# A degree histogram from threshold columns written by ScalarE, in place of one-hot compares on VectorE

### What is the reference?

```python
h   = relu(layernorm(x) @ Wp.T + bp)
agg = segment_sum(edge_weight[:, None] * (h ** 2)[src], dst, num_segments=N) ** 0.5
x   = x + h @ W1.T + b1 + agg @ W2.T + b2          # GNN layer
...
hh    = (layernorm(x) @ W_gat).reshape(M, HEADS, NUM_EXPERTS)
e     = leaky_relu(a_src[src] + a_dst[dst])         # per edge of edge_index, plus loops
alpha = softmax of e over the edges of one dst      # segment_max, segment_sum
agg   = segment_sum(hh[src] * alpha, dst)
gate  = softmax of the top two of the layernormed scores
out   = x + sum over experts of gate * (gelu(x @ W1[e] + b1[e]) @ W2[e] + b2[e])
```

### Which lines change?

The histogram's two factors are no longer one-hot. ScalarE writes, for each of 8 chunks of 128 columns, sign(value + 0.5 - v) for 128 thresholds v of the low 7 bits and 50 thresholds of the high bits, 178 activations per chunk, into the memory of x (`big_x`), which has only one buffer for a chunk. TensorE multiplies them in 16 pieces of 64 matmuls; a piece reads, per matmul, one column of every threshold. Differences of neighbouring rows (a matmul with `apart_lo`) and columns then give the counts. As the chunks overwrite x, SyncE loads x again when the last piece is done, and the bias is added after that. In the plan, `marks` follows the last sort stage, the pieces go to the steps 9, 10, 17, 18 and so on to 65 and 66, and `cum` and the seven bias items follow, one per step.

```diff
-HIST_CH = 16
+HT = 128
+NHT = FC // HT
+NHI = NT + 1
+HPIECE = 2
+HIST_AT = 9
+HIST_EVERY = 8
...
+        ge_lo = carve(big_x, 0, P * HT // 2).bitcast(BF16).rearrange("p (c t) -> p c t", t=HT)
+        ge_hi = carve(big_x, P * HT // 2, NHI * HT // 2).bitcast(BF16).rearrange("p (c t) -> p c t", t=HT)
...
+            sp.wait_ge(hist_mm, NHT * HPIECE)
+            for g in range(NG):
+                sp.dma_start(x_all[:, g * GT:(g + 1) * GT, :],
+                             x[g * GN:(g + 1) * GN, :].rearrange("(t p) d -> p t d", p=P)).then_inc(x_again, 16)
...
+            def thresholds(c):
+                cols = bass.ds(c * HT, HT)
+                for v in range(P):
+                    nc.scalar.activation(ge_lo[:, v, :], lo_bf[:, cols], ACT.Sign, bias=below[:, v:v + 1])
+                for v in range(NHI):
+                    op = nc.scalar.activation(ge_hi[:, v, :], hi_bf[:, cols], ACT.Sign, bias=below[:, v:v + 1])
+                op.then_inc(hist_rdy, 1)
+            act.wait_ge(half_rdy, 1)
+            act.wait_ge(ln_xn, NG)
+            thresholds(0)
+            with act.Fori(1, NHT) as c:
+                act.wait_ge(hist_mm, HPIECE * c)
+                thresholds(c)
...
             def histogram(c):
-                pe.wait_ge(hist_rdy, c + 1)
-                for t in range(HIST_CH):
-                    mm = nc.tensor.matmul(ps[:, 4, 0:64], oh_lo[:, c % 2, t, :], oh_hi[:, c % 2, t, :],
-                                          start=(c == 0 and t == 0), stop=(c == FC // HIST_CH - 1 and t == HIST_CH - 1))
+                if c % HPIECE == 0:
+                    pe.wait_ge(hist_rdy, c // HPIECE + 1)
+                else:
+                    pe.wait_ge(hist_mm, c)
+                n = HT // HPIECE
+                for t in range((c % HPIECE) * n, (c % HPIECE + 1) * n):
+                    mm = nc.tensor.matmul(ps[:, 4, 0:NHI], ge_lo[:, :, t], ge_hi[:, :, t],
+                                          start=(c == 0 and t == 0), stop=(c == NHT * HPIECE - 1 and t == HT - 1))
                 mm.then_inc(hist_mm, 1)
...
-            def histogram(c):
-                if c >= 2:
-                    dve.wait_ge(hist_mm, c - 1)
-                cols = slice(c * HIST_CH, (c + 1) * HIST_CH)
-                V.tensor_tensor(oh_lo[:, c % 2], bc(iota_bf[:, :].unsqueeze(1), [P, HIST_CH, P]),
-                                bc(lo_bf[:, cols].unsqueeze(2), [P, HIST_CH, P]), ALU.is_equal).then_inc(dv, 1)
-                chain[0] += 1
-                V.tensor_tensor(oh_hi[:, c % 2], bc(iota_bf[:, 0:64].unsqueeze(1), [P, HIST_CH, 64]),
-                                bc(hi_bf[:, cols].unsqueeze(2), [P, HIST_CH, 64]), ALU.is_equal).then_inc(hist_rdy, 1)
...
                     dve.wait_ge(bias_in, 32)
+                    dve.wait_ge(x_again, 16 * NG)
...
-    work += [("hist", c, 0) for c in range(FC // HIST_CH)]
-    work += [("bias", g, 0) for g in range(NG)]
-    work += [("cum", 0, 0), ("marks", 0, 0)]
+    work += [("marks", 0, 0)]
+    late = [("cum", 0, 0)] + [("bias", g, 0) for g in range(NG)]
...
+    for c in range(NHT * HPIECE):
+        at = HIST_AT + HIST_EVERY * (c // HPIECE) + c % HPIECE
+        while len(steps) <= at:
+            steps.append([])
+        steps[at].append(("hist", c, 0))
+    for item in late:
+        steps.append([item])
```

More of the change, by code:

```diff
@@ L132, in gnn_ffn @@
         hi_bf = carve(big_t, 11 * FC + FC // 2, FC // 2).bitcast(BF16)
-        oh_lo = carve(big_t, 4 * FC, HIST_CH * P).bitcast(BF16).rearrange("p (s t c) -> p s t c", s=2, c=P)
-        oh_hi = carve(big_t, 8 * FC, HIST_CH * 64).bitcast(BF16).rearrange("p (s t c) -> p s t c", s=2, c=64)
+        ge_lo = carve(big_x, 0, P * HT // 2).bitcast(BF16).rearrange("p (c t) -> p c t", t=HT)
+        ge_hi = carve(big_x, P * HT // 2, NHI * HT // 2).bitcast(BF16).rearrange("p (c t) -> p c t", t=HT)
         b12 = carve(big_t, 6 * FC, 2 * D).rearrange("p (s d) -> p s d", s=2)
@@ L189, in gnn_ffn @@
         lower = sb("lower", [P, P])
+        apart_lo = sb("apart_lo", [P, P])
+        below = sb("below", [P, P])
+        joint = sb("joint", [P, 64])
         ones = sb("ones", [P, P])
@@ L282, in gnn_ffn @@
         feat_tp = sem("feat_tp")
+        half_rdy, x_again = sem("half_rdy"), sem("x_again")
         bias_in, ln_rs, h_cp, feat_ev = sem("bias_in"), sem("ln_rs"), sem("h_cp"), sem("feat_ev")
@@ L440, in _ @@
                                base=0, pattern=[[1, P]], channel_multiplier=-1).then_inc(pool_c, 1)
+            pool.memset(apart_lo[:, :], 0.0).then_inc(pool_c, 1)
+            pool.wait_ge(pool_c, 7)
+            pool.affine_select(out=apart_lo[:, :], in_=apart_lo[:, :], compare_op=ALU.not_equal, fill=1.0,
+                               base=0, pattern=[[-1, P]], channel_multiplier=1).then_inc(pool_c, 1)
+            pool.wait_ge(pool_c, 8)
+            pool.affine_select(out=apart_lo[:, :], in_=apart_lo[:, :], compare_op=ALU.not_equal, fill=-1.0,
+                               base=-1, pattern=[[-1, P]], channel_multiplier=1).then_inc(pool_c, 1)
+            pool.wait_ge(pool_c, 9)
+            pool.affine_select(out=apart_lo[:, :], in_=apart_lo[:, :], compare_op=ALU.not_equal, fill=1.0,
+                               base=P - 1, pattern=[[-1, P]], channel_multiplier=P).then_inc(pool_c, 1)
             pool.memset(aggT, 0.0).then_inc(clear, 1)
@@ L809, in _ @@
                         pe.wait_ge(cum_rdy, 1)
-                        nc.tensor.matmul(ps[:, 4, 64:128], lower[:, :], cum[:, 0, :], start=True, stop=True)
-                        nc.tensor.matmul(ps[:, 4, 128:192], ones[:, :], cum[:, 0, :], start=True, stop=True).then_inc(cum_mm, 1)
+                        nc.tensor.matmul(ps[:, 4, 64:64 + NT], apart_lo[:, :], cum[:, 5, 0:NT], start=True,
+                                         stop=True).then_inc(cum_mm, 1)
+                        pe.wait_ge(cum_rdy, 2)
+                        nc.tensor.matmul(ps[:, 4, 128:192], lower[:, :], cum[:, 0, :], start=True, stop=True)
+                        nc.tensor.matmul(ps[:, 4, 192:256], ones[:, :], cum[:, 0, :], start=True, stop=True).then_inc(cum_mm, 1)
                     elif kind == "length":
@@ L976, in _ @@
             dve.wait_ge(dv, chain[0])
-            step(V.tensor_copy(sgn[:, :], sgn_i[:, :]))
+            step(V.tensor_copy(sgn[:, :], sgn_i[:, :]), V.tensor_scalar(below[:, :], iota_row[:, :], -1.0, 0.5, ALU.mult, ALU.add))
             step(V.tensor_scalar(sgn[:, :], sgn[:, :], -2.0, 1.0, ALU.mult, ALU.add))
@@ L1149, in halves @@
                 step(V.tensor_scalar(half_i, e_dst, 7, None, ALU.logical_shift_right))
-                step(V.tensor_copy(hi_bf, half_i))
-            def histogram(c):
-                if c >= 2:
-                    dve.wait_ge(hist_mm, c - 1)
-                cols = slice(c * HIST_CH, (c + 1) * HIST_CH)
-                V.tensor_tensor(oh_lo[:, c % 2], bc(iota_bf[:, :].unsqueeze(1), [P, HIST_CH, P]),
-                                bc(lo_bf[:, cols].unsqueeze(2), [P, HIST_CH, P]), ALU.is_equal).then_inc(dv, 1)
-                chain[0] += 1
-                V.tensor_tensor(oh_hi[:, c % 2], bc(iota_bf[:, 0:64].unsqueeze(1), [P, HIST_CH, 64]),
-                                bc(hi_bf[:, cols].unsqueeze(2), [P, HIST_CH, 64]), ALU.is_equal).then_inc(hist_rdy, 1)
+                V.tensor_copy(hi_bf, half_i).then_inc(half_rdy, 1)
+                dve.wait_ge(half_rdy, 1)
             def into_rows(at):
@@ L1179, in positions @@
             def positions():
-                dve.wait_ge(hist_mm, FC // HIST_CH)
-                V.tensor_copy(cum[:, 0, :], ps[:, 4, 0:64]).then_inc(cum_rdy, 1)
-                dve.wait_ge(cum_rdy, 1)
+                dve.wait_ge(hist_mm, NHT * HPIECE)
+                step(V.tensor_copy(joint[:, 0:NHI], ps[:, 4, 0:NHI]))
+                step(V.tensor_tensor(cum[:, 5, 0:NT], joint[:, 0:NT], joint[:, 1:NHI], ALU.subtract))
+                V.tensor_scalar(cum[:, 5, 0:NT], cum[:, 5, 0:NT], 0.25, None, ALU.mult).then_inc(cum_rdy, 1)
                 dve.wait_ge(cum_mm, 1)
-                step(V.tensor_copy(cum[:, 2, :], ps[:, 4, 128:192]))
+                V.tensor_copy(cum[:, 0, 0:NT], ps[:, 4, 64:64 + NT]).then_inc(cum_rdy, 1)
+                dve.wait_ge(cum_mm, 2)
+                step(V.tensor_copy(cum[:, 2, :], ps[:, 4, 192:256]))
                 step(V.tensor_tensor_scan(cum[:, 1, :], ones[:, 0:64], cum[:, 2, :], 0.0, ALU.mult, ALU.add))
                 step(V.tensor_tensor(cum[:, 1, :], cum[:, 1, :], cum[:, 2, :], ALU.subtract))
-                step(V.tensor_tensor(cum[:, 1, :], cum[:, 1, :], ps[:, 4, 64:128], ALU.add),
+                step(V.tensor_tensor(cum[:, 1, :], cum[:, 1, :], ps[:, 4, 128:192], ALU.add),
                      V.tensor_scalar(has[:, :], cum[:, 0, 0:NT], 0.0, None, ALU.is_gt))
@@ L1239, in do @@
                     swap_stage(a, b)
-                elif kind == "hist":
-                    histogram(a)
                 elif kind == "cum":
@@ L1570, in plan_steps @@
```

(7 more changed lines are left out.)

### Where does the old version spend its time?

How to read it: one execution, slowest core, us unless ns; L and a number is a source line. 1 busy time by engine, 2 the same in 40 slices (tenths; PEclk the granted TensorE clock), 3 DMA queues, 4 the chain that set the end, 5 groups by cost and what they waited for, 6 DMA issues and landing times.

```text
span 2750.7 us, 23236 instructions
## 1 busy us (share of the span) xinstructions
PE 1433.2 (52%) x6355; PEld 1025.0 (37%) x6355; DVE 1171.3 (43%) x3143; ACT 349.7 (13%) x531; POOL 1975.8 (72%) x1963
## 2 busy tenths in 40 slices
PE   4433333432233333233348699999995877877100
PEld 3323333432222333233235365656552544544000
DVE  7676666665555555542225421221121122122288
ACT  2100000000000000000004232332321222222010
POOL 1577777778888888877754777777777777777540
PEclk8756666665555556556659899999997888988555
DMA  7121111111111111111112422221221222212575
GB/s 203 56 85 46 48 46 47 48 45 45 34 33 41 35 32 33 32 46 51 50 38 72 129 45 46 48 48 42 59 63 16 48 48 42 48 21 48 171 258 192
DMA packets 144747, 174.50 MB, mean 63 GB/s; under 512 B 61166, under 2 KB 113656, under 8 KB 144563
## 3 DMA queue, kind: packets, MB, share of 16 engines
q0 software_dynamic: 55424, 65.19, 11.9%
q1 hardware_dynamic: 76327, 76.53, 8.9%
q10 hardware_dynamic: 12940, 32.09, 3.4%
HBM read 114.90 MB, written 59.31 MB: 63 GB/s over the span
## 4 chain that ended last, share of the span: by engine, by line
issue 34%; POOL 33%; PE 16%; DVE 12%; DMA 2%; DVEq 1%; SPq 1%; ACT 1%; POOLq 0%; ACTq 0%
POOL big_h L518 27%; PE ps L780 10%; POOL ring L462 4%; DVE big_x L1541 2%; PE ps L796 2%; DVE big_t L1129 1%; DVE ring L1056 1%; DVE big_t L1130 1%; PE ps L842 1%; DMA ring<-hp_tab,g_idx 1%; PE ps L843 1%; PE ps L859 1%; PE ps L747 1%; PE ps L788 1%; SPq L321 1%
## 5 line engine op out<-in xcount | busy, mean ns | idle before, releaser
L462 POOL DMA_INDIRECT ring<-hp_tab,g_idx x832 | 1039.2, 1249 | 246.5 <-issue 229.7
L518 POOL DMA_INDIRECT big_h<-src_tab,f_idx x800 | 765.8, 957 | 239.7 <-issue 236.2
L780 PE MATMUL ps<-ring 128*128 128x128 f32 x1664 | 382.2, 423 | 899.0 <-issue 701.7
L780 PEld LDWEIGHTS ps<-ring 128*128 128x128 f32 x1664 | 358.2, 327 | 917.8 <-issue 874.8
L897 PE MATMUL ps<-big_t,big_x 128*128 (+1 forms) x896 | 382.4, 584 | 146.2 <-ACT big_x L646 126.6
L909 PE MATMUL ps<-big_x 128*112 128x256 f32 x1792 | 440.6, 389 | 10.0 <-ACT big_x L646 10.0
L1373 DVE TENSOR_TENSOR big_h<-big_h 128x128 f32<-128x128 f32 x25 | 7.3, 292 | 796.4 <-DMA big_h<-src_tab,f_idx 796.4
L909 PEld LDWEIGHTS ps<-big_x 128*112 128x112 f32 x1792 | 304.3, 177 | 104.4 <-issue 21.4
L897 PEld LDWEIGHTS ps<-big_t,big_x 128*128 128x128 f32 x896 | 178.9, 205 | 317.6 <-issue 220.9
L1064 DVE TENSOR_TENSOR big_h<-big_h,ps 128x128 f32 x104 | 30.1, 289 | 492.3 <-PE ps L780 456.6
L1056 DVE TENSOR_SCALAR ring<-iota_row,g_cols 128x128 f32<-128x128 f32 x832 | 227.4, 367 | 5.5 <-PE ps L747 3.4
(11 more groups left out here) (288 smaller groups left out, 1146.5 us busy)
## 6 DMA issues: line engine op xcount, KB each, us to landing
y_tab<-ring ACTq DMA_DIRECT2D x14, 1792.0 KB, 7.6
big_t<-y_tab SPq DMA_DIRECT2D x9, 2048.0 KB, 10.5
ring<-hp_tab,g_idx POOLq DMA_INDIRECT x832
big_h<-src_tab,f_idx POOLq DMA_INDIRECT x800, 2.4
rec_tab<-big_h SPq DMA_DIRECT2D x25, 384.0 KB
big_x<-x SPq DMA_DIRECT2D x7, 896.0 KB, 12.1
x_tab<-big_x SPq DMA_DIRECT2D x7, 896.0 KB
big_x<-x_tab SPq DMA_DIRECT2D x1, 6272.0 KB, 22.2
```

The costliest lines, as they stand in the source:

```text
L462: pool.indirect_dma_start(out=g_ring[:, s, j, :], out_offset=None, in_=hp_tab, in_offset=bass.IndirectOffsetOnAxis(ap=g_idx[:, h, s * ET + ...
L518: pool.indirect_dma_start(out=rec_in[:, s, j, :], out_offset=None, in_=src_tab, in_offset=bass.IndirectOffsetOnAxis(ap=f_idx[:, s, j:j + 1 ...
L780: mm = nc.tensor.matmul(ps[:, s, 0:P], g_ring[:, s, j, :], oh_ring[:, s, j, :], start=(j == 0), stop=(j == ET - 1))
```

### What were the times without the change?

| | before |
|---|---|
| time, three runs | 2753.42, 2762.67, 2762.04 us (median 2762.04) |
| profiled execution, span | 2750.7 us |
| TensorE busy (matmul) | 1433.2 us, 52% |
| VectorE busy | 1171.3 us, 43% |
| ScalarE busy | 349.7 us, 13% |
| GpSimd busy | 1975.8 us, 72% |
| gathers of the aggregation, GpSimd L462, 832 | 1039.2 us, mean 1249 ns |
| histogram compares, VectorE L1156, 64 of 128x2048 | 146.3 us, mean 2286 ns |
| histogram compares, VectorE L1159, 64 of 128x1024 | 78.1 us, mean 1220 ns |

### What was expected?

The prediction took the gathers to set the aggregation's pace: faster gathers and the stall cancel, ending at about 1425 us either way, and the x load with strided matmuls adds 8 us, giving 2770 us, range 2730 to 2825.

### Faster or slower?

Change in run time: +2.6%.

The changed kernel takes 2832.73 us (median of 4 runs, 2825.38 to 2838.61) against 2761.71 us before: a ratio of 1.0262, 95% interval 1.0241 to 1.0283. It is slower by 71 us.

What follows compares the result with a forecast made beforehand.

Steps and rivals of the forecast that it cites:

- "same": The whole kernel's time stays about as before: chance 0.40, against 0.22 faster and 0.38 slower.
- the wait: Behind the sort, `marks` awaits the sorted keys: VectorE resumes at 853 us, gathers stall from about 670 to 866 us.
- The gain: Gathers after the sort: removing the one-hot compares raises their rate from 49 to about 76 in 100 us.
- Gain and stall: Gathers from 624 us on: faster rate and stall cancel, the last ending at about 1425 us before and after.
- The step that failed: Second load of x (6.3 MB) amid the gathers, plus matmuls over strided columns: together an estimated 8 us added.
- The slower case that the prediction named: ScalarE at 0.42 us per activation: a chunk takes 75 us and holds TensorE, about 2835 us; slower overall had 0.38.

### Why was the prediction wrong, and where it was right?

The prediction was 2770 us, a range of 2730 to 2825 us, with "same" the likeliest by a little. The kernel took 2832.7 us, 2.6% more than before.

**The main cause.** Two costs together outweigh the gain, and each was taken away alone. The first is a wait. The new plan puts `marks`, which reads the sorted keys, directly behind the sort, and `marks` waits for 128 row copies that SyncE issues one after the other, 221 us. VectorE stands still in its program order for 220.3 us, and GpSimd, whose ring is full a good 30 us later, for 197.5 us. Moving `marks` back to the end of the plan, and nothing else, gave 2641.8 us, 191 us less. Without this wait the change is a gain of 4%. The second cost is TensorE's reads of the threshold columns at a stride of 256 bytes. With the columns in blocks of 8, read at a stride of 16 bytes, and `marks` where the change puts it, the kernel took 2751.4 us, 81 us less and no longer slower than before. If the two costs add up, the gain that they outweigh is an estimated 201 us (191 + 81 - 71). The prediction had the wait in its sum; the strided reads it took for almost nothing.

**The gain was seen rightly.** The prediction held that the one-hot compares slow the gathers (49 in 100 us against 76). The trace of the kernel before shows how. VectorE, then GpSimd, in one group after the sort:

```profile
636.29 2.29 DVE L1156 TENSOR_TENSOR big_t<-iota_bf,big_t 128x2048 bf16<-128x2048 bf16 x1
638.49 1.22 DVE L1159 TENSOR_TENSOR big_t<-iota_bf,big_t 128x1024 bf16<-128x1024 bf16 x1
639.62 2.29 DVE L1156 TENSOR_TENSOR big_t<-iota_bf,big_t 128x2048 bf16<-128x2048 bf16 x1
641.83 1.22 DVE L1159 TENSOR_TENSOR big_t<-iota_bf,big_t 128x1024 bf16<-128x1024 bf16 x1
```

```profile
636.47 7.40 POOL L462 DMA_INDIRECT ring<-hp_tab,g_idx  x1 [0.30 <-issue]
644.17 0.94 POOL L462 DMA_INDIRECT ring<-hp_tab,g_idx  x1 [0.30 <-issue]
```

One gather takes about as long as the four compares run; 29 gathers of the kernel before take 7.0 to 7.5 us, one in nearly every group with compares. With the compares gone, the changed kernel starts 78 or 79 gathers in 100 us from 1200 us on.

**Gain and stall do cancel.** The prediction had about 34 gathers run into the stall, the rest resume at about 866 us, and the last one end at about 1425 us, as before the change. With the threshold columns in blocks of 8, so that TensorE reads at 16 bytes' stride, everything else as in the change, 34 gathers run into the stall, the rest resume at 866.6 us, the last one starts at 1423.7 us (before the change at 1423.5 us), and the kernel takes 2751.4 us, 0.3% less than before. That sum was right in its parts, to a few microseconds.

**The step that failed** is the term "the second load of x amid the gathers and the matmuls over strided columns add an estimated 8 us". It measured 81 us: 2832.7 less the 2751.4 of the blocked layout, in which x is loaded twice as well, so the load isn't part of it. The last gathers lie 79 us apart, 63 of them already at the end of the sort (687.4 against 624.4 us). The prediction put the strided matmuls and the load together at 8 us, with no price for what the strided reads do to the other engines. The 1024 matmuls run in 16 pieces of 64, 10.7 us each, and each matmul reads 128 and 50 values that lie 256 bytes apart. While a piece runs, VectorE's sort instructions of 128x512 go from 0.69 us to up to 7.73 us, and a gather beside them from 0.94 to up to 8.61 us. All engines beside the piece that starts at 327.16 us:

```profile
326.44 1.03 POOL L487 DMA_INDIRECT ring<-hp_tab,g_idx  x1 [0.30 <-issue]
326.69 3.50 DVE L1177 TENSOR_TENSOR big_t<-big_t 128x512 f32<-128x512 f32 x1
327.16 10.68 PE L841 MATMUL ps<-big_x 128*128 128x50 bf16 x64
327.78 8.61 POOL L487 DMA_INDIRECT ring<-hp_tab,g_idx  x1 [0.30 <-issue]
329.14 7.73 DVE L1178 TENSOR_TENSOR big_t<-big_t 128x512 f32<-128x512 f32 x1
336.69 0.94 POOL L487 DMA_INDIRECT ring<-hp_tab,g_idx  x1 [0.30 <-issue]
```

The gathers suffer only together with VectorE. One piece runs while VectorE stands still, waiting for the sorted keys, and beside it the gathers keep nearly their full speed, 0.94 to 1.30 us:

```profile
715.77 10.72 PE L841 MATMUL ps<-big_x 128*128 128x50 bf16 x64
715.95 0.94 POOL L487 DMA_INDIRECT ring<-hp_tab,g_idx  x1 [0.30 <-issue]
717.20 1.30 POOL L487 DMA_INDIRECT ring<-hp_tab,g_idx  x1 [0.30 <-issue]
718.80 0.94 POOL L487 DMA_INDIRECT ring<-hp_tab,g_idx  x1 [0.30 <-issue]
```

So the strided reads stretch VectorE's instructions, and a gather stands beside a stretched instruction as it stood beside the compares. Whether VectorE would be stretched as much with GpSimd idle, no piece shows.

Ten pieces come before the end of the sort, so each cost it about 6.3 us on average; of the other 16 us the five pieces after the wait are the likely cause, which no run separates. The load of x itself held VectorE for 7.7 us, off the path of the gathers.

The Trainium skill's page SBUF — State Buffer says (Who interferes with whom) that only the port pair of VectorE and GpSimd causes contention between engines. VectorE's rows disagree: its instructions are stretched only while TensorE reads at the wide stride; the measurement decides.

**The slower case that the prediction named** (ScalarE too slow at 0.42 us per activation, about 2835 us) has nearly the measured time but isn't what happened: an activation took 0.293 us and ScalarE waited for TensorE. So the nearness of the two times is luck. ScalarE can be made the limit: with the columns laid out so that it writes with a stride, a chunk took 102.7 us, TensorE waited 25 us for it, and the kernel took 2880.6 us.

**What stays open.** Whether the 128 weights or the 50 moving values do the harm, and at which stride between 64 and 256 bytes it begins, wasn't tried. Nor was the blocked layout together with `marks` at the end; by the two measured differences, 191 and 81 us, it would take an estimated 2560 us if they add up.

### What carries over to other kernels?

When work moves off an engine, follow in the new order the waits that the old work had covered: a 221 us chain of small transfers held up nothing as long as the histogram's compares ran in its time, and cost 191 us once the consumer stood right behind it. Where one engine writes a tile and another reads it across, choose the layout for both: blocks of 8 kept the writer at 0.293 us per instruction and the reader harmless, while each of the two extremes cost 80 us or more. An engine that is idle half the time isn't free to use: look at the durations of the others' instructions while it runs.

### What did the runs show of the hardware?

The same 64 matmuls (128 weights, 50 moving values, bf16) took 1.80 us with neighbouring values at a granted clock of 1.00 and 2.85 us at 0.50 (TensorE's two levels, 2.4 and 1.2 GHz), 6.3 us at a stride of 16 bytes, 6.5 us at 64 bytes and 10.7 us at 256 bytes. The strided ones took the same at a granted clock of 0.50 as at 0.65 (256 bytes) or 0.78 (16 bytes). The Trainium skill's page Advanced Engine Details and Errata (SBUF Cachelines) says that full speed needs consecutive accesses in one line of 16 bytes; the step from neighbouring values to 16 bytes agrees, and the equal times at 16 and 64 bytes too, while the further step at 256 bytes goes beyond it. Of these strides only 256 bytes slowed other engines: a 128x512 sort instruction of VectorE took up to 7.73 us there, and beside the pieces at 16 and 64 bytes 0.70 us at most; the longest gather of the sort's stretch took 8.61 us, and 2.18 us at 16 bytes, at 64 bytes and in the kernel before. Gathers beside a piece at 256 bytes kept 0.94 to 1.30 us while VectorE stood still.

ScalarE's write of 128 bf16 values took 0.293 us to neighbouring places and in runs of 8 or 32, and 0.573 us (73.34 us for 128) when each value lay 256 bytes from the next.

VectorE's compares of two bf16 inputs (2.29 and 1.22 us each) held up a gather on GpSimd for as long as a row of four of them ran (7.40 us beside 7 us of compares). The sort's f32 operations with two inputs in SBUF (0.42 and 0.69 us each) hardly did: 2.18 us at most in that stretch of the kernel before. Whether the type or the length of the single instruction makes the difference wasn't tried.
